# Attention scores: q and k kept in 32 bits, one 32-bit product per 64-row half in place of three 16-bit ones

**Profile.** The page is one execution under the profiler, slowest core; times in us unless marked ns, Lnnn a source line. Parts: engine busy times, 40 slices in busy tenths (PEclk is TensorE's granted clock), DMA queues, the critical chain, the costliest instruction groups (busy, mean ns, idle before and its releaser), DMA issues.

```text
span 3024.2 us, 71858 instructions
## 1 busy us (share of the span) xinstructions
PE 2878.1 (95%) x26306; PEld 2212.0 (73%) x26306; DVE 2052.7 (68%) x5399; ACT 1764.0 (58%) x4355; POOL 1465.4 (48%) x1867
## 2 busy tenths in 40 slices
PE   5789999999999999959999999999999999999998
PEld 3677888888888888837767676767777676767676
DVE  4567888888888888856565656566665656566664
ACT  3568888888888888844444444444444444444443
POOL 2356666666666666643434243433434342434333
PEclk8789999999999999979999999999999999999999
DMA  8762323222222222234545444554545454445542
GB/s 285 270 227 84 86 89 89 86 82 83 82 77 79 77 75 76 70 88 83 108 81 106 85 94 92 98 95 83 104 84 109 80 100 92 93 94 96 97 79 30
DMA packets 429762, 301.54 MB, mean 100 GB/s; under 512 B 267862, under 2 KB 368504, under 8 KB 429412
## 3 DMA queue, kind: packets, MB, share of 16 engines
q1 hardware_dynamic: 349460, 186.08, 23.9%
q0 software_dynamic: 57856, 67.12, 13.4%
q10 hardware_dynamic: 22096, 43.75, 4.0%
HBM read 122.24 MB, written 134.74 MB: 85 GB/s over the span
## 4 chain that ended last, share of the span: by engine, by line
PE 79%; DVE 5%; SPq 5%; ACT 4%; issue 3%; DMA 3%; POOL 0%; ACTq 0%; DVEq 0%; POOLq 0%
PE ps_s L719 9%; PE ps_s L721 8%; PE ps_s L720 8%; PE ps_t L721 6%; PE ps_t L719 6%; PE ps_t L720 6%; PE ps_s L750 5%; SPq L376 5%; PE ps_s L746 4%; PE ps_v L777 4%; ACT sb_ex L547 3%; DVE sb_mn L992 3%; PE ps_v L719 3%; PE ps_v L721 3%; PE ps_v L720 3%
## 5 line engine op out<-in xcount | busy, mean ns | idle before, releaser
L671 ACT ACTIVATE sb_g<-ps_s,sb_b1e 128x512 f32<-128x512 f32 (+1 forms) x768 | 458.5, 601 | 360.5 <-PE ps_s L721 355.3
L515 POOL TENSOR_TENSOR sb_spare<-sb_spare 1x1 f32<-1x1 f32 x320 | 177.8, 556 | 977.1 <-ACT sb_y L681 976.5
L547 ACT ACTIVATE sb_ex<-ps_s,sb_mn 128x77 f32<-128x77 f32 x2048 | 469.4, 341 | 163.1 <-DVE sb_mn L992 163.1
L719 PE MATMUL ps_s<-sb_xT,sb_w_hi 128*128 128x512 f16 (+1 forms) x1536 | 519.3, 338 | 26.6 <-DMA sb_xT<-slot_table 16.0
L516 POOL DMA_INDIRECT out_x<-sb_y,sb_toki x320 | 500.9, 1565 | 59.4 <-issue 59.4
L720 PE MATMUL ps_s<-sb_xT,sb_w_hi 128*128 128x512 f16 (+1 forms) x1536 | 517.6, 337 | 0.0
L721 PE MATMUL ps_s<-sb_xT,sb_w_lo 128*128 128x512 f16 (+1 forms) x1536 | 517.6, 337 | 0.0
L681 ACT ACTIVATE sb_y<-sb_z,sb_eww 128x256 f32<-128x256 f32 x320 | 162.5, 508 | 589.9 <-DVE sb_z L1215 589.9
L1204 DVE TENSOR_TENSOR sb_h_lo<-sb_g,sb_h_hi 128x512 f16<-128x512 f32 (+1 forms) x768 | 450.6, 587 | 26.4
L435 POOL TENSOR_TENSOR sb_pg<-sb_ex,sb_gp 128x616 f32<-128x616 f32 x256 | 355.3, 1388 | 174.5 <-ACT sb_ex L547 171.6
L720 PE MATMUL ps_t<-sb_w_lo,sb_h_hi 128*128 128x256 f16 x1536 | 418.7, 273 | 0.0
(11 more groups left out here) (173 smaller groups left out, 6675.3 us busy)
## 6 DMA issues: line engine op xcount, KB each, us to landing
slot_table<-sb_h_lo ACTq DMA_DIRECT2D x20, 2072.0 KB, 9.2
sb_w1st<-in_w SPq DMA_DIRECT2D x32, 1024.0 KB, 5.6
sb_w2st<-in_w SPq DMA_DIRECT2D x32, 1024.0 KB, 5.4
sb_xin<-in_x SPq DMA_DIRECT2D x64, 256.0 KB
sb_res<-in_x SPq DMA_DIRECT2D x64, 256.0 KB, 3.3
out_x<-sb_x SPq DMA_DIRECT2D x64, 256.0 KB, 2.2
sb_kblk<-sb_kc SPq DMA_DIRECT2D x512, 9.6 KB, 1.9
out_x<-sb_y,sb_toki POOLq DMA_INDIRECT x320, 3.9
```

What stands on the lines that cost most here:

```text
L547: ins = act.activation(ex[:, j % 2, SK * h:SK * h + SK], ps_s[:, h // HB, SK * (h % HB):SK * (h % HB) + SK], ACT.Exp, bias=mn[:, j % 2, h: ...
L671: act.activation(g32[:, f % 2, 0:n], up_bank(f)[:, 0:n], ACT.Gelu, bias=b1e[:, par, f:f + 1], scale=1.0 / WS).then_inc(gelu_done, 1)
L719: pe.matmul(o, a_hi, b_hi, start=first, stop=False)
```

**Old kernel.**

| what | value |
|---|---|
| median of 3 runs | 3024.1 us (3021.37 to 3024.73) |
| the profiled execution, its own time | 3025.95 us |
| its span | 3024.2 us |
| TensorE busy | 2878.1 us (95%) |
| TensorE weight loads busy | 2212.0 us (73%) |
| VectorE busy | 2052.7 us (68%) |
| ScalarE busy | 1764.0 us (58%) |
| GpSimd busy | 1465.4 us (48%) |
| q1 (the DMA queue of the issues by SyncE) | 349460 packets, 186.08 MB |

**Computes.**

```python
x = x + xattn(layernorm(x), ctx, ctx, group_prob, mask, ...)   # x (64, 256, 256), ctx (64, 77, 256)
x = x + ffn(layernorm(x), ...)                                 # 32 experts, the top 2 of each token

# in xattn: 16 heads of 16 columns
q = split_heads(query @ wq_k + wq_b)                           # (64, 16, 256, 16)
k = split_heads(key_in @ wk_k + wk_b)                          # (64, 16,  77, 16)
logits = einsum('bhqd,bhkd->bhqk', q, k) / sqrt(16)
logits = logits + (1.0 - mask) * -1e9
attn = softmax(logits) * group_prob
out = einsum('bhqk,bhkd->bhqd', attn, v) @ wo_k + wo_b
```

**Modification.** q and k are written once, by ScalarE, as 32-bit numbers; the two VectorE operations that made the rests are gone, and what waited for them waits for the copies. Each unit issues one 32-bit product per bank in place of three 16-bit ones. `kc` and `kblk` hold as many bytes as before.

```diff
-        kc = sb("kc", [P, DC, 2, SK], F16)
-        kblk = sb("kblk", [P, 2, DC, 2, HB * SK], F16)
-        q_hi = sb("q_hi", [P, 2, DC, S], F16)
-        q_lo = sb("q_lo", [P, 2, DC, S], F16)
+        kc = sb("kc", [P, DC, SK])
+        kblk = sb("kblk", [P, 2, DC, HB * SK])
+        q32 = sb("q32", [P, 2, DC, S])
...
-                    sp.wait_ge(k_lo_done, s.n + 1)
+                    sp.wait_ge(k32_done, s.n + 1)
...
                     for h in range(HC):
-                        sp.dma_start(kblk[DH * h:DH * h + DH, s.par, :, :, SK * (h % HB):SK * (h % HB) + SK],
-                                     kc[DH * h:DH * h + DH, :, :, :]).then_inc(k_spread[s.par], 16)
+                        sp.dma_start(kblk[DH * h:DH * h + DH, s.par, :, SK * (h % HB):SK * (h % HB) + SK],
+                                     kc[DH * h:DH * h + DH, :, :]).then_inc(k_spread[s.par], 16)
...
-                    act.activation(kc[:, :, 0, :], ps_a[:, 0:DC * SK].rearrange("p (c k) -> p c k", c=DC), ACT.Copy,
-                                   scale=1.0 / WS).then_inc(k_hi_done, 1)
+                    act.activation(kc[:, :, :].rearrange("p c k -> p (c k)"), ps_a[:, 0:DC * SK], ACT.Copy,
+                                   scale=1.0 / WS).then_inc(k32_done, 1)
...
-                    act.activation(q_hi[:, a.par, :, :].rearrange("p c s -> p (c s)"), ps_b[:, :], ACT.Copy,
-                                   scale=1.0 / WS).then_inc(q_hi_done, 1)
+                    act.activation(q32[:, a.par, :, :].rearrange("p c s -> p (c s)"), ps_b[:, :], ACT.Copy,
+                                   scale=1.0 / WS).then_inc(q32_done, 1)
...
-                products = [(q_hi, 0), (q_hi, 1), (q_lo, 0)]
-                for i in range(3):
-                    q, m = products[i]
-                    for n in range(2):
-                        rows_n = slice(HB * DH * n, HB * DH * (n + 1))
-                        pe.matmul(ps_s[:, n, 0:HB * SK], q[rows_n, b.par, c, P * t:P * t + P], kblk[rows_n, b.par, c, m, :],
-                                  start=(i == 0), stop=False)
+                for n in range(2):
+                    rows_n = slice(HB * DH * n, HB * DH * (n + 1))
+                    pe.matmul(ps_s[:, n, 0:HB * SK], q32[rows_n, b.par, c, P * t:P * t + P], kblk[rows_n, b.par, c, :],
+                              start=True, stop=False)
...
-                if a.exists():
-                    dve.wait_ge(k_hi_done, a.n + 1)
-                    dve.scalar_tensor_tensor(kc[:, :, 1, :], ps_a[:, 0:DC * SK].rearrange("p (c k) -> p c k", c=DC), 1.0 / WS,
-                                             kc[:, :, 0, :], ALU.mult, ALU.subtract).then_inc(k_lo_done, 1)
...
-                if a.exists():
-                    dve.wait_ge(q_hi_done, a.n + 1)
-                    dve.scalar_tensor_tensor(q_lo[:, a.par, :, :].rearrange("p c s -> p (c s)"), ps_b[:, :], 1.0 / WS,
-                                             q_hi[:, a.par, :, :].rearrange("p c s -> p (c s)"), ALU.mult, ALU.subtract).then_inc(q_lo_done, 1)
```

More of the change, by code:

```diff
@@ L256, in moe_kernel @@
         xnT_done, xnT_hi_done, xnT_lo_done = sem("xnT_done"), sem("xnT_hi_done"), sem("xnT_lo_done")
-        k_done, k_hi_done, k_lo_done = sem("k_done"), sem("k_hi_done"), sem("k_lo_done")
-        q_done, q_hi_done, q_lo_done = sem("q_done"), sem("q_hi_done"), sem("q_lo_done")
+        k_done, k32_done = sem("k_done"), sem("k32_done")
+        q_done, q32_done = sem("q_done"), sem("q32_done")
         v_done, v32_done = sem("v_done"), sem("v32_done")
@@ L413, in _ @@
         def _(pool):
-            pool.memset(kblk[:, :, :, :, :], 0.0).then_inc(zeroed, 1)
+            pool.memset(kblk[:, :, :, :], 0.0).then_inc(zeroed, 1)
             pool.memset(pg[:, :, UW:UP], 0.0).then_inc(zeroed, 1)
@@ L736, in scores @@
                     pe.wait_ge(k_spread[b.par], 16 * HC * (b.pair + 1))
-                    pe.wait_ge(q_lo_done, b.n + 1)
+                    pe.wait_ge(q32_done, b.n + 1)
                     pe.wait_ge(neg_done, b.n + 1)
@@ L871, in one_step @@
                     if a.exists():
-                        pe.wait_ge(q_lo_done, a.n + 1)
+                        pe.wait_ge(q32_done, a.n + 1)
                     for t in range(TT):
@@ L877, in one_step @@
                 if a.exists():
-                    pe.wait_ge(k_lo_done, a.n + 1)
+                    pe.wait_ge(k32_done, a.n + 1)
                     for n in range(NJ):
```

**Outcome.** The kernel needs nearly the same time, 0.45% more.

The changed kernel takes 3037.61 us (median of 5 runs, 3036.26 to 3038.75) against 3024.1 us before: 13.5 us slower, ratio 1.0045 with an interval of 1.003 to 1.0059. The span of the profiled execution went from 3024.2 to 3035.2 us.

A forecast was written before the change was run, and what follows sets the result against it. The prediction took TensorE to bound the first stage and summed 3024 + 84 for longer products - 24 for removed waits to near 3084 us. It gave 8 times in 10 between 3005 and 3142 us.

The forecast's parts named there:

- what bounds the first stage: First stage: TensorE bounds it, busy 387.77 of 400 us, while VectorE and ScalarE have more room.
- a 32-bit product for two instructions: Score products on TensorE: each 32-bit product is two instructions, as the five of the v product appear as ten.
- 0.33 us more per unit: A unit's score products on TensorE: about 0.33 us longer than the 0.50 us before.
- the 84 us: Score products over the whole kernel: the longer products add 84 us over 256 units.
- full overlap: Score products, strongest way to the other side: halves overlap fully, 0.52 us a unit, waits go, 3003 us; no separate chance.
- all 256 units: Score products: the extra 0.33 us was charged to 256 units, 84 us in all.
- 0.37 us a step: TensorE's waits for the rest of q and spread of k: 7.7 us in 21 steps, at most 24 in 64.
- +84 and -24: Whole kernel: 84 us more for products, 24 us back from waits, on 3024 us, near 3084 us.
- The direction: Whole kernel: chance 0.70 slower by over 0.2%, 0.08 within 0.2%, 0.22 faster by over 0.2%.

**Why the prediction was right about the direction and wrong about the size.**

**The main cause, as measured.** The kernel became 13.5 us slower because two terms nearly cancel. The 32-bit score products hold TensorE, which bounds the first stage, 0.72 us a unit in place of 0.50; with them alone (VectorE's two operations and the waits for them put back) the kernel took 3068.79 us, 44 us more than the kernel before. The waits for VectorE's rests went; with that alone (16-bit products, the rests written once as zeros) it took 2989.11 us, 35 us less.

**What held TensorE.** The forecast took TensorE to be what bounds the first stage. That was right: it was busy 387.77 of 400 us before and 395.77 after, and of the four distances from one unit of a batch to the next, three grew by 0.21 to 0.22 us, what the products of a unit grew by.

**The cost of the products.** The forecast took a 32-bit product for two instructions, and that was right: the two products of a unit appear as four, and on one half of the rows these follow each other at 0.26 us. Its 0.33 us more per unit, and with it the 84 us, is a term that no run shows. In the trace of the changed kernel the four start as two pairs, at 800.56 and 800.93, and a unit takes 0.72 us, where it took 0.50: the growth is 0.22 us. With both products moved to one half a unit took 1.23 us and the kernel 3162.36: the two halves overlap in full.

**The price of full overlap.** For two halves that overlap in full the forecast gave 0.52 us a unit, hence 3003 us in all, and that was too low as well: no run shows the 0.52, and the halves overlapped in full at 0.72. It left out the first weight load, which stands ahead of the first product with nothing to hide it: 0.11 us for 32-bit weights, 0.02 before for 16-bit ones. With 64 weight columns in place of 128 that piece fell to 0.06 us and the kernel to 3024.55 us. It also left out the 0.09 us between the end of the last pair and the masks; what fills them is not shown. They stood in the old 0.50 us too, so the three 16-bit pairs cost 0.39 us, not 0.50. The 0.22 us of growth are 0.13 of streaming (two times 0.26 less three times 0.13) and 0.09 of exposed weight load.

Only the first load is paid for. With both products on one half a load began at 802.66, while the product that had started on the same rows at 802.65 ran, and the products still followed each other at 0.26 us. So here the later loads were hidden, on the same rows too.

**The number of units that pay.** The forecast charged all 256 units. In the first 200 us TensorE stands idle for the spread of k in any case (35.4 us before, 31.2 after, over some eight steps), and this idle time can take in longer products. TensorE's waits in the first 200 us, before and after (total us, times, longest):

```profile
PE ps_s L746 <- DMA sb_kblk<-sb_kc: 35.4, 7, 8.6
```

```profile
PE ps_s L742 <- DMA sb_kblk<-sb_kc: 31.2, 7, 7.9
```

The ninth batch's transposes of x start at 221.6 us before and 217.6 us after, so the early steps lost nothing. That the longer products, and not the spread in half as many pieces, took the 4 us of idle time is not shown. From there to the last batch, 55 steps or 220 units, a step went from 19.14 to 19.39 us, which is 14 us.

**The waits.** The mechanism was right: the wait of the transposes for the rest of q, and that of the first unit for the spread of k, both went. Their size was off. The forecast read 0.37 us a step from TensorE's idle time before the products that waited, hence at most 24 us; with VectorE's two operations and the waits for them gone, and the 16-bit products kept, the kernel gained 35 us and a step took 18.51 us in place of 19.14 (over the same 55 steps), 0.62 us less. The step that failed is reading the length of a wait from the idle time. On TensorE a busy interval runs to the product's modelled end, which covers the start of the wait (in the changed kernel the transposes start at 807.69, before the modelled end of the v products, 806.55 and 1.29). The wait for the rest of q showed 0.20 us, but the distance from the v products to the transposes fell from 1.49 to 1.13 us when the wait went, which is 0.36. The other 0.26 us of the 0.62 are the wait for the spread of k, where the idle time shows 0.19 (10.5 us in 55 steps).

**The sum.** The forecast had +84 and -24, which makes 3084 us. The parts measured +44 and -35 each by itself, and both together +13.5, for 3037.61 us. With the waits gone the products cost 48.5 us (2989.11 to 3037.61), which is 0.22 us in each of 220 units; with the waits in place only 44, as the longer products cover part of the wait for the spread of k. Of the 46 us between forecast and measurement about 28 are the growth of a unit (0.33 against 0.22 us in 256 units), 8 the units that do not pay (256 against 220, at 0.22 us), and 11 the size of the waits.

**The direction.** That it came out right was partly luck. The forecast was for a slower kernel because of its 0.33 us more per unit; for the full overlap that the runs showed, it had 3003 us, a faster one. What made the kernel slower all the same is the exposed weight load, which the forecast did not have: as an estimate from the pieces above, the streaming alone (0.13 us in 220 units) costs 29 us, less than the 35 of the waits, and the weight load (0.09 us) another 20.

**What to carry to other kernels.**

Price a short run of products on TensorE by the distances of the starts, and name three pieces: the first weight load if nothing hides it, the streaming, and the gap before the first product on other rows. Here the streaming grew from 0.39 to 0.52 us, which is 4 to 3, but the unit from 0.50 to 0.72, since the load of 32-bit weights, 0.11 us to the next load where that of 16-bit ones took 0.02, is paid at the start of each short run. The length of a wait, too, is read from the starts with and without it, and not from the idle time before it (0.36 us against 0.20 here). A change that moves work from one engine to another and also removes a wait should be taken apart before it is judged: here the half that removed the waits was worth 35 us, and the half that paid for it cost 44.

**What the runs showed of the hardware that was not expected.**

A 32-bit product appears as two instructions, and with two products on the two halves of the rows the four instructions ran as two pairs, at starts 0.36 us apart, though the program gives one product after the other. Two 32-bit products side by side on 64 rows each thus took 0.72 us, where four instructions on one half took 1.23 us. The load of 128 columns of 32-bit weights took 0.11 us from its start to the next load, that of 64 columns 0.06, and that of 128 columns of 16-bit weights 0.02. From the last pair on half the rows to the first product on all rows some 0.09 us passed beyond the streaming, with 16-bit and with 32-bit operands alike; what fills them is not shown.
